# One maximum of an attention kernel, before or behind a set of expert weights on VectorE

## The diff under test

In each step from the sixth on, the maximum of group 3 of the first attention is taken in front of the sixth set of expert weights (h = 5) and no longer behind it. The mean of the last part's normalisation (`mean_d`), which stood between the two, keeps its place behind the weights.

```diff
@@ -1503,9 +1503,9 @@
                 at(s - 3, expert_weights, 4)
                 at(s - 5, stats_d)
                 at(s - 1, largest, 2)
+                at(s - 1, largest, 3)
                 at(s - 3, expert_weights, 5)
                 at(s - 5, mean_d)
-                at(s - 1, largest, 3)
                 at(s - 2, pairs_first)
                 at(s - 3, expert_weights, 6)
                 at(s - 2, top_rest)
```

## What the kernel has to compute

```python
# first attention: 16 heads of 8 columns
scores = jnp.einsum('bhqd,bhkd->bhqk', Q, K) / scale
attn = jax.nn.softmax(scores, axis=-1)
out = jnp.einsum('bhqk,bhkd->bhqd', attn, V)
x = x + out.transpose(0, 2, 1, 3).reshape(B, T_q, D_MODEL) @ W_o.T
...
# feed-forward: 8 heads, 32 x 32 = 1024 experts, 16 taken for each row and head
sim = jnp.einsum('bthpd,hkpd->pbthk', q, keys)
s1, i1 = jax.lax.top_k(sim[0], K)
s2, i2 = jax.lax.top_k(sim[1], K)
all_scores = (s1[..., :, None] + s2[..., None, :]).reshape(B, T, HEADS, K * K)
final_scores, pk = jax.lax.top_k(all_scores, K)
hidden = gelu(jnp.einsum('btd,bthkd->bthk', x_norm, wd)) * relu(final_scores)
x = x + jnp.einsum('bthk,bthkd->btd', hidden, wu)
...
# then a second attention (with strides) and an int8 product, not touched here
```

## Where the time went without the edit

| | us |
|---|---|
| median of 3 runs | 1020.53 (1016.77 to 1021.02) |
| profiled execution | 1022.34 |
| its span | 1020.4 |
| VectorE (DVE) busy | 940.4 (92%) |
| TensorE (PE) busy | 903.7 (89%) |
| ScalarE (ACT) busy | 730.8 (72%) |
| GpSimd (POOL) busy | 704.5 (69%) |
| of VectorE: `b_w<-b_sum`, 224 of 1.329 us | 296.7 |
| of VectorE: `b_w<-b_here`, 32 of 2.814 us | 90.0 |

### One profiled run, no edit

How to read it: one execution, slowest core, us unless ns; L and a number is a source line. 1 busy time by engine, 2 the same in 40 slices (tenths; PEclk the granted TensorE clock), 3 DMA queues, 4 the chain that set the end, 5 groups by cost and what they waited for, 6 DMA issues and landing times.

```text
span 1020.4 us, 24245 instructions
## 1 busy us (share of the span) xinstructions
PE 903.7 (89%) x7424; PEld 730.5 (72%) x7424; DVE 940.4 (92%) x3459; ACT 730.8 (72%) x2274; POOL 704.5 (69%) x471
## 2 busy tenths in 40 slices
PE   7776889999999999998999999999999999999885
PEld 6555677777777777877777777777777787777774
DVE  3668998999999999999999999999999999989882
ACT  3444777878687778877787787877877777777453
POOL 1345777687677777877778778777787777767830
PEclk9889998999899999999999999999999999989895
DMA  5000000000000000000000000000000000000000
GB/s 150 6 6 4 4 6 7 10 9 9 9 2 9 10 9 9 9 10 9 3 8 9 10 9 10 9 9 5 6 10 9 10 9 7 4 2 4 4 4 11
DMA packets 20543, 11.20 MB, mean 11 GB/s; under 512 B 3904, under 2 KB 20160, under 8 KB 20288
## 3 DMA queue, kind: packets, MB, share of 16 engines
q1 hardware_dynamic: 19168, 8.08, 2.9%
q10 hardware_dynamic: 1248, 1.57, 0.5%
HBM read 7.54 MB, written 2.10 MB: 9 GB/s over the span
## 4 chain that ended last, share of the span: by engine, by line
DVE 43%; issue 30%; POOL 14%; PE 7%; ACT 5%; DVEq 0%; DMA 0%; ACTq 0%; POOLq 0%
DVE b_w L1269 14%; POOL b_sum L980 11%; DVE b_crest L1227 5%; DVE b_ctop L1233 4%; ACT a_kbd L753 3%; PE H L466 3%; DVE b_rest L1206 3%; DVE c_nmax L1299 3%; DVE a_nmax L1165 3%; DVE b_cg L1276 2%; POOL a_qkt L970 2%; DVE b_ctop L1220 2%; ACT a_p L762 1%; PE PT L415 1%; PE M L404 1%
## 5 line engine op out<-in xcount | busy, mean ns | idle before, releaser
L980 POOL TENSOR_TENSOR b_sum<-b_sim 128x1024 f32<-128x1024 f32 x224 | 493.2, 2218 | 101.4 <-DVE b_w L1269 101.4
L1269 DVE SCALAR_TENSOR_TENSOR b_w<-b_sum,b_thr 128x1024 f32<-128x1024 f32 x224 | 296.7, 1329 | 0.5 <-issue 0.3
L466 PE MATMUL H<-const,b_w 128*128 128x128 f32 x2048 | 280.6, 285 | 6.4 <-DVE b_w L1269 6.3
L466 PEld LDWEIGHTS H<-const,b_w 128*128 128x128 f32 x2048 | 237.1, 147 | 28.4 <-DVE b_w L1269 12.2
L849 ACT ACTIVATE c_p<-SC,c_nmax 128x128 f32<-128x128 f32 (+3 forms) x512 | 110.1, 332 | 42.8 <-DVE c_nmax L1299 42.7
L1008 POOL TENSOR_TENSOR b_cand<-b_rest,b_top 128x256 f32<-128x256 f32 x32 | 49.4, 1545 | 99.7 <-DVE b_rest L1206 99.7
L762 ACT ACTIVATE a_p<-M,a_nmax 128x128 f32<-128x128 f32 x256 | 75.2, 407 | 51.7 <-DVE a_nmax L1165 51.7
L1269 DVE SCALAR_TENSOR_TENSOR b_w<-b_here,b_thr 128x1024 f32<-128x1024 f32 x32 | 90.0, 2814 | 0.0
L964 POOL TENSOR_TENSOR rstd<-variance,neghalf 128x4 f32<-128x4 f32 (+3 forms) x37 | 34.4, 930 | 76.6 <-DVE variance L1141 74.5
L731 ACT ACT_TABLE_LOAD x64 | 82.1, 1283 | 1.1
L404 PE MATMUL M<-const,a_p 128*128 128x128 f32 x256 | 44.6, 301 | 42.1 <-ACT a_p L762 42.0
(11 more groups left out here) (169 smaller groups left out, 2118.6 us busy)
## 6 DMA issues: line engine op xcount, KB each, us to landing
a_x<-in_x_dram SPq DMA_DIRECT2D x32, 64.0 KB, 2.1
out_dram<-d_out SPq DMA_DIRECT2D x32, 64.0 KB, 1.7
a_ctx<-in_ctx_dram SPq DMA_DIRECT2D x64, 8.0 KB, 1.6
raw<-in_L_ffn_wq_dram ACTq DMA_DIRECT2D x1, 1024.0 KB, 5.9
a_ctx<-in_ctx_dram SPq DMA_DIRECT2D x32, 32.0 KB, 1.9
a_ctx<-in_ctx_dram SPq DMA_DIRECT2D x32, 16.0 KB, 1.7
raw<-n_L_ffn_expert_down_dram SPq DMA_DIRECT2D x1, 512.0 KB, 4.9
up_sb<-in_L_ffn_expert_up_dram SPq DMA_DIRECT2D x1, 512.0 KB, 5.0
```

What stands on the lines that cost most here:

```text
L466: last = pe.matmul(H[:, c * P:(c + 1) * P], b_w[:, h % NW, c * P:(c + 1) * P], ident, start=(h == 0 and c % 4 == 0), stop=(h == EH - 1), i ...
L980: pool.tensor_tensor(b_sum[:, (len(THERE) * t + k) % NS, :].rearrange("p (i j) -> p i j", j=NKEY), b_sim[:, t % 2, 2 * h, :].unsqueeze(2). ...
L1269: dve.scalar_tensor_tensor(b_w[:, h % NW, :], of, b_thr[:, t % 2, h:h + 1], of, ALU.is_ge, ALU.mult)\
```

## Expected

The prediction took VectorE to bound the kernel where the change acts. A saving of 28 x 0.6 = 17 us, with nothing counted for shorter waits on TensorE, gave 1004 us, with a range of 1000 to 1011.

## Timing with the edit

New time over old: 0.9749, so faster.

| | before | after |
|---|---|---|
| median, us | 1020.77 (4 runs, 1016.77 to 1021.75) | 995.36 (4 runs, 990.12 to 997.01) |
| profiled execution, us | 1022.34 | 997.01 |
| its span, us | 1020.4 | 995.1 |
| VectorE busy, us | 940.4 | 922.8 |
| `b_w<-b_here`, 32 of them, mean us | 2.814 | 2.294 |

The ratio is 0.9749, with a 95% interval of 0.9705 to 0.9794: about 25 us less. That is outside the forecast range, which began at 1000.

The account below looks back on a forecast made before the run.

Parts of the forecast that it names:

- VectorE bounds the kernel: Where the change acts, VectorE's pieces follow without gaps; from 300 to 900 us its largest wait sums to 4.9 us.
- the sixth weights stand still while GpSimd's pair sum runs: Sixth weights take 3.00 us against the seventh's 1.26: they wait for the pair sum's end, then run 1.1 us.
- the maximum would not be held: Group 3's maximum (0.65 us) reads PSUM; put in front, it runs from 517.96 to 518.55, inside the weights' standstill.
- a step would shorten by 0.6 us, 17 us in 28 steps: The sixth weights still end at 520.96, what follows moves up by 0.6 us; 28 x 0.6 = 17 us less.
- by a microsecond or two: ScalarE's exponentials of group 3 lose their wait, giving TensorE room; VectorE's four waits on it may shorten this much.
- may take as much back: A throttled TensorE may cost as much as the microsecond or two gained in VectorE's four waits on it.
- the kernel would be slower, 1037 us: Maximum held, or GpSimd's next operation ahead of the weights: weights and mean 0.6 us late every step; slower, chance 0.03.

## Review

### Why the prediction was right on the first gain and missed the second

The main cause of the outcome is two gains. One is 0.59 us less of VectorE in each step; the other is that TensorE's clock no longer falls, which had cost VectorE 11.9 us in seven waits. Over 27 steps of the profiled executions they make 15.9 + 11.9 = 27.8 of the 27.9 us gained; the start, on which the change does not act, happened to take 3.4 us longer after it and the end took 0.8 us less, so the two spans are 25.3 us apart.

- **That VectorE bounds the kernel and the sixth weights stand still while GpSimd's pair sum runs: right, but for the seven steps told below, in which VectorE waited for TensorE.** The weights took 3.01 us before, 2.42 us with the 0.59 us maximum in front, 2.10 us with a 0.8 us piece in front instead, and 1.74 us when GpSimd alone was given a short operation at that moment. In all four kernels they end 1.1 us after the GpSimd operation of that moment does. The Trainium skill, in "SBUF — State Buffer", section "Who interferes with whom", states that a VectorE instruction with two SBUF inputs contends with a GpSimd instruction that reads SBUF, calls this an exclusive lock, and has the order of issue decide who blocks. The durations just given agree with the lock. On the order, the pair sum started 0.57 us ahead of the weights after the change and went first; before, it went first too, though the profile has it start 0.02 us behind them.
- **That the maximum would not be held, and that a step would shorten by 0.6 us, 17 us in 28 steps: right.** A step went from 28.82 to 28.23 us; 28 x 0.59 is 16.5 us. The maximum, a `tensor_reduce`, took its usual 0.6 us beside a running pair sum. The same section of the Trainium skill states that `tensor_reduce` never contends on this chip, and this trace agrees.
- **That VectorE's waits on TensorE would shorten "by a microsecond or two": wrong, and the step that failed.** The term measured 11.9 us, and the sum that gave 1004 us (1020.5 less 17) had it at nothing. The forecast counted the four waits from 300 to 900 us (4.9 us), not the seven of the 27 steps, and took them as a lack of room that TensorE, rid of its wait for the exponentials, would no longer have. Their cause was not asked for. In each of those steps TensorE's granted clock had fallen from 1.00 (2.4 GHz) to 0.50 (1.2 GHz). It fell in the 1.4 us in which TensorE stood still for the exponentials of group 3: the four transposes right behind that gap took 1.08 or 1.09 us in just those seven steps, and 0.63 in the other 20. Taking away the gap took away the fall. With extra transposes put into that gap and nothing else changed, the kernel of before took 1007.1 us and not 1021.2.
- **That a throttled TensorE "may take as much back": wrong in sign.** The granted clock read 1.00 over the stretch from 100 to 880 us after the change. The Trainium skill, in "TensorE: Matmul & The Clock Gate", section "What's actually happening", says that the clock is set by how busy the engine has been recently. That fits a clock that falls in a gap of TensorE's work; which gap brought it down here is told by the runs.
- **That the kernel would be slower, 1037 us, if the maximum was held too or GpSimd's next operation got in ahead of the weights: neither happened.** In the step read after the change GpSimd's next operation, a short sum, was due at 509.99, the weights had been issued at 508.69, and they went first.

Two runs keep the two gains apart. With the maximum in front and 0.6 us of other VectorE work behind, the step was 28.82 us again, no wait of VectorE on TensorE was left, and the time was 1008.2 us against 1021.2: the second gain without the first. With another VectorE piece of 0.8 us in front and the maximum left behind, the first gain was larger (0.79 us a step), but the gap of TensorE stayed, its clock fell in 11 of 27 steps, and only 9.2 us came out of it (1012.0 us). A third run bears out the first gain: with VectorE's order left alone and GpSimd's short operation put where the pair sum had been, a step lost 1.07 us, TensorE's gap all but closed with it, and the kernel took 979.0 us. So what was moved mattered as much as where to: the maximum is both hidden and wanted early by ScalarE and then TensorE.

What stays open is why this gap brings the clock down and another of nearly its length does not, and why it did so in 7 of 27 steps before. With the maximum in front and other VectorE work behind, TensorE stood still 1.20 to 1.32 us a step behind 16 transposes of weights and its clock stayed up; before, it stood still 1.42 to 1.47 us behind four transposes and eight small products of the first attention and, ahead of them, the second attention's scores. Whether the work ahead of the gap, its length or its place decides was not tried; the run that filled the gap left 0.56 us of it and also put more work ahead of it. The falls are not haphazard: with the other piece in front, they came in every second step from 169 to 518 us. What they keep time with is not shown.

### What to carry to other kernels

Where one operation takes longer than its twins of the same size, look at what another engine runs at that very moment: the extra time is a wait, written as duration, and a piece that the other engine does not hold is free in front of it, as far as it fits into the wait. When an engine off the critical path shows a few long waits that end on it, read its granted clock in just those steps before giving them a price, because a short gap in every step can be paid for by a slow stretch in some. Where there is a choice of pieces to hide, take the one that some other engine waits for.

### What the runs showed of the hardware that was not expected

- A gap of 1.43 to 1.46 us in TensorE's work was enough for its granted clock to go from 1.00 to 0.50, in 7 of 27 steps; the other 20 had gaps as long (1.42 to 1.47 us) and kept it. In the first of the seven it stayed there until the 178th us, some 7 us. The seven cost VectorE 0.81 to 2.34 us each.
- More work made a kernel faster: some 0.9 us of repeated transposes in each step (1.53 us for twelve against 0.66 for four), in a gap, brought 14 us.
- A mutual wait of VectorE and GpSimd appears as duration on either side, on whichever came second. With GpSimd's order changed, its pair sum went from 1.90 to 2.90 us and its short sum from 1.61 to 0.63 us. By the profile the weights of before began at 517.96 and the pair sum at 517.98, yet the pair sum went first. Start times 0.02 us apart do not tell who has to wait; the durations do.
